# Graph attention: the maxima at segment ends brought to the nodes in float32, with a ScalarE copy out of PSUM

## The diff under test

The segment-end product becomes a float32 product, with the float32 one-hot `OH` as weights and the masked maxima themselves (5 or H+1 columns) moving. Three DVE operations per step go (`join_seg`, `split_seg`, `rest_of_seg`), and so does ACT's second one-hot, `OHB`. What PE leaves in PSUM is copied to `segout`, which now has two buffers, by ACT, behind the exponentials and ahead of the one-hots. The list `closing` is written in another order: `attend` first, then `chunk_max`, `seg_rhs`, `new_max`, `sum_scores`, `split_max`, `take_sums`, `rest_of_max`, `weigh`. A semaphore that three operations of DVE shared becomes three; the last waits of a layer also ask for the copies.

```diff
-        OHB = [spare[RING // 2 + i // 2][:, i % 2 * 256:(i % 2 + 1) * 256].bitcast(BF16) for i in range(RING)]
...
-        segrhs = sb("segrhs", [P, 3 * CH * 5])
-        segout = sb("segout", [P, CH * 5])
+        segrhs = sb("segrhs", [P, CH * 5])
+        segout = [sb(f"segout{i}", [P, CH * 5]) for i in range(2)]
...
                         act.activation(wt[:, :, C], fall[:, 0:KH], ACT.Exp, scale=-1.0).then_inc(S["weight"], 1)
+                    if on(s + 2):
+                        act.wait_ge(S["seg_max"], s + 3)
+                        act.copy(segout[u % 2][:, 0:CH * (H + 1)], bank(5, CH * (H + 1))).then_inc(S["seg_out"], 1)
+
                     held(act, S["onehot"], s + AHEAD)
...
                     held(act, S["scattered"], s)
-                    act.activation(OHB[(u + AHEAD) % RING], far, ACT.Relu, scale=-1.0, bias=1.0)
                     act.activation(OH[(u + AHEAD) % RING][:, :], far, ACT.Relu, scale=-1.0,
                                    bias=1.0).then_inc(S["onehot"], 1)
...
                     if on(s + 2):
                         pe.wait_ge(S["onehot"], s + 3)
-                        pe.wait_ge(S["seg_parts"], s * 3 + 9)
+                        pe.wait_ge(S["seg_rhs"], s + 3)
                         held(pe, S["seg_out"], s + 2)
                         for c in range(CH):
-                            m = pe.matmul(seg_max[:, c * 3 * (H + 1):(c + 1) * 3 * (H + 1)],
-                                          OHB[(u + 2) % RING][:, c * P:(c + 1) * P],
-                                          seg_parts[:, :, c * (H + 1):(c + 1) * (H + 1)], start=True, stop=True)
+                            m = pe.matmul(seg_max[:, c * (H + 1):(c + 1) * (H + 1)],
+                                          OH[(u + 2) % RING][:, c * P:(c + 1) * P],
+                                          segrhs[:, c * (H + 1):(c + 1) * (H + 1)], start=True, stop=True)
                         m.then_inc(S["seg_max"], 1)
...
-                def join_seg(s, u):
-                    dve.wait_ge(S["seg_max"], s + 1)
-                    dve.tensor_reduce(by_chunk(segout[:, 0:CH * (H + 1)]),
-                                      seg_max.rearrange("p (c k h) -> p c h k", c=CH, k=3), AX.X,
-                                      ALU.add).then_inc(S["seg_out"], 1)
...
-                    so = by_chunk(segout[:, 0:CH * (H + 1)])
+                    so = by_chunk(segout[u % 2][:, 0:CH * (H + 1)])
                     dve.wait_ge(S["seg_out"], s + 1)
...
-                def split_seg(s, u):
...
-                def rest_of_seg(s, u):
...
-                closing = [(join_seg, 1), (seg_rhs, 2), (attend, 3), (split_seg, 2), (chunk_max, 1), (rest_of_seg, 2),
-                           (sum_scores, 3), (new_max, 1), (take_sums, -1), (split_max, 1), (weigh, 0), (rest_of_max, 1)]
+                closing = [(attend, 3), (chunk_max, 1), (seg_rhs, 2), (new_max, 1), (sum_scores, 3), (split_max, 1),
+                           (take_sums, -1), (rest_of_max, 1), (weigh, 0)]
```

More of the change, by code:

```diff
@@ L307, in build @@
         GAT = [sems(f"gat {l} edges", "projected", "summed", "leaky", "attended", "score",
-                    "score_t", "scanned", "scan_back", "seg_parts", "seg_max", "seg_out", "chunk_max",
-                    "max_drop", "kept",
-                    "far", "scale", "max_parts", "max_of_edge", "edge_max", "delta", "fall", "weight", "weighted", "rescaled", rows=3)
+                    "score_t", "scanned", "scan_back", "seg_rhs", "seg_max", "seg_out", "chunk_max",
+                    "new_max", "max_drop", "kept",
+                    "far", "scale", "max_split", "max_rest", "max_of_edge", "edge_max", "delta", "fall", "weight", "weighted", "rescaled", rows=3)
                for l in range(3)]
@@ L998, in sum_weighted, with body @@
                     m.then_inc(S["scattered"], 1)
-                def body(s, u, S=S, H=H, C=C, KH=KH, project=project, sum_weighted=sum_weighted, max_parts=max_parts,
-                         seg_parts=seg_parts):
+                def body(s, u, S=S, H=H, C=C, KH=KH, project=project, sum_weighted=sum_weighted, max_parts=max_parts):
                     if on(s):
-                        pe.wait_ge(S["max_parts"], s * 3 + 3)
+                        pe.wait_ge(S["max_rest"], s + 1)
                         for c in range(CH):
@@ L1353, in _ @@
                 term = [bank(1), bank(2)]
-                score_t, scan_back, seg_max = bank(3, P, KH), bank(4, KH + CH), bank(5, 3 * CH * (H + 1))
+                score_t, scan_back, seg_max = bank(3, P, KH), bank(4, KH + CH), bank(5, CH * (H + 1))
                 max_of_edge, sums = bank(6, 3 * KH), bank(7, HC)
@@ L1384, in new_max @@
                     dve.tensor_reduce(mnew[:, 0:H], sval[:, 0:KH + H].rearrange("p (c h) -> p h c", c=CH + 1), AX.X,
-                                      ALU.max).then_inc(S["max_parts"], 1)
+                                      ALU.max).then_inc(S["new_max"], 1)
                 def split_max(s, u):
-                    dve.wait_ge(S["max_parts"], s * 3 + 1)
+                    dve.wait_ge(S["new_max"], s + 1)
                     dve.tensor_tensor(mnew[:, H:2 * H], mnew[:, 0:H], high_half(mnew[:, 0:H]),
-                                      ALU.subtract).then_inc(S["max_parts"], 1)
+                                      ALU.subtract).then_inc(S["max_split"], 1)
                 def rest_of_max(s, u):
-                    dve.wait_ge(S["max_parts"], s * 3 + 2)
+                    dve.wait_ge(S["max_split"], s + 1)
                     dve.tensor_tensor(mnew[:, 2 * H:3 * H], mnew[:, H:2 * H], high_half(mnew[:, H:2 * H]),
-                                      ALU.subtract).then_inc(S["max_parts"], 1)
+                                      ALU.subtract).then_inc(S["max_rest"], 1)
                 def max_drop(s, u):
-                    dve.wait_ge(S["max_parts"], s * 3 + 1)
+                    dve.wait_ge(S["new_max"], s + 1)
                     dve.tensor_tensor(mdif[u % 2][:, 0:H], sval[:, KH:KH + H], mnew[:, 0:H],
@@ L1453, in seg_rhs @@
                     dve.tensor_tensor(by_chunk(segrhs[:, 0:CH * (H + 1)]), by_chunk(scan_back, True),
[L1454 to L1467 removed]
+                                      lst[:, :, None].to_broadcast([P, CH, H + 1]), ALU.mult).then_inc(S["seg_rhs"], 1)
                 def take_sums(s, u):
@@ L1503, in _ @@
                 take_sums(STEPS - 1, (STEPS - 1) % RING)
-                for k, more in (("projected", 4), ("onehot", AHEAD),
+                for k, more in (("projected", 4), ("onehot", AHEAD), ("seg_out", 2),
                                 ("score_t", 3), ("scan_back", 2)):
```

12 lines of the change are left out of this document (1 added, 11 removed).

## What the kernel has to compute

```
m = xl[src] + xr[dst] + e
m = jnp.where(m > 0, m, 0.2 * m)
s = jnp.einsum('ehc,hc->eh', m, att)
smax = jax.ops.segment_max(s, dst, num_segments=n)
ex = jnp.exp(s - smax[dst])
den = jax.ops.segment_sum(ex, dst, num_segments=n)
alpha = ex / den[dst]
out = jax.ops.segment_sum(xl[src] * alpha[:, :, None], dst, num_segments=n)
```

## Baseline

| | before |
|---|---|
| median of 3 runs | 8692.02 us (8689.75 to 8706.2) |
| the profiled execution | 8689.93 us |
| its span in the profile | 8688.1 us |
| mean granted TensorE clock | 0.905 of 2.4 GHz |
| busy share of the span: PE, PEld, DVE | 80%, 52%, 60% |
| busy share: ACT, POOL | 39%, 54% |

### Its profile

One profiled execution on the slowest core, in us unless ns is written; L12 is line 12 of the kernel. 1 busy time (PEld: TensorE's weight loads), 2 busy tenths in 40 slices (PEclk: granted clock), 3 DMA queues, 4 the chain that ended last, 5 costly groups with the idle time before them and its releaser, 6 DMA issues.

```text
span 8688.1 us, 176408 instructions
## 1 busy us (share of the span) xinstructions
PE 6968.6 (80%) x43345; PEld 4531.6 (52%) x43346; DVE 5188.9 (60%) x16617; ACT 3361.2 (39%) x10389; POOL 4700.8 (54%) x5386
## 2 busy tenths in 40 slices
PE   4999999986777777887777877778678787677775
PEld 2444448974445444444444445555555555455554
DVE  5888884113112211222112259999989999889999
ACT  1000113012222211111111147777677777666665
POOL 0000000006777577776777757766477766477773
PEclk9999999998999978888788889998888999899998
DMA  1000118652333322222222223333233333233332
GB/s 46 8 30 37 47 53 331 252 189 75 87 88 91 84 59 59 60 60 57 59 60 60 60 63 92 92 86 84 65 92 92 86 86 85 68 91 92 90 89 59
DMA packets 501752, 731.61 MB, mean 84 GB/s; under 512 B 128746, under 2 KB 406593, under 8 KB 485012
## 3 DMA queue, kind: packets, MB, share of 16 engines
q1 hardware_dynamic: 350484, 414.14, 14.5%
q0 software_dynamic: 150528, 308.58, 13.4%
HBM read 597.78 MB, written 124.32 MB: 83 GB/s over the span
## 4 chain that ended last, share of the span: by engine, by line
DVE 19%; issue 16%; POOL 12%; PE 9%; DMA 7%; DVEq 2%; POOLq 1%; SPq 0%; ACT 0%; ACTq 0%
POOL rows_and_onehots L545 12%; DMA rows_and_onehots<-node_table,idx 6%; DVE w L1413 3%; DVE ps L1424 3%; PE ps L984 2%; PE ps L995 1%; PE ps L920 1%; PE ps L987 1%; DVEq L1269 1%; DVE sval L1406 1%; DVE hr L1480 1%; DVE mnew L1384 1%; DVE mnew L1395 1%; DVE mnew L1390 1%; DVE segrhs L1461 1%
## 5 line engine op out<-in xcount | busy, mean ns | idle before, releaser
L545 POOL DMA_INDIRECT rows_and_onehots<-node_table,idx x4704 | 4552.0, 968 | 1496.6 <-issue 1162.8
L1292 DVE TENSOR_TENSOR agg<-agg,ps 128x128 f32 x660 | 190.1, 288 | 2229.7 <-PE ps L808 2221.6
L540 POOL COPY idx<-src_g 128x8 int32 (+1 forms) x594 | 131.4, 221 | 2327.3 <-DMA node_table<-hr 2247.7
L680 ACT ACTIVATE w<-ps 128x512 f32<-128x512 f32 x663 | 396.0, 597 | 2511.3 <-PE ps L920 2511.3
L920 PE MATMUL ps<-rows_and_onehots,ident 128*128 x1326 | 859.7, 735 | 614.4 <-POOLq L555 612.5
L808 PEld LDWEIGHTS ps<-rows_and_onehots,w 128*128 128x128 f32 x5280 | 785.0, 219 | 466.9 <-issue 397.9
L984 PE MATMUL ps<-w_L_gnn_We,hr 128*128 128x512 f32 x1344 | 874.0, 737 | 74.0 <-DMA w<-turned_onehots_bf 39.9
L757 ACT ACTIVATE hr<-iota_d,dloc 128x128 f32<-128x128 f32 x2724 | 860.1, 386 | 1.5 <-ACT xrb L725 0.9
L912 PE MATMUL ps<-w_L_conv_edge,ea 65*128 65x512 f32 x1326 | 823.6, 707 | 31.5 <-DMA ea<-in_ea 24.8
L808 PE MATMUL ps<-rows_and_onehots,w 128*128 128x128 f32 x5280 | 825.9, 306 | 1.9 <-issue 1.9
L987 PEld LDWEIGHTS ps<-xrb,w 128*128 128x128 bf16 x8064 | 573.8, 106 | 468.5 <-issue 468.5
(11 more groups left out here) (229 smaller groups left out, 11507.0 us busy)
## 6 DMA issues: line engine op xcount, KB each, us to landing
w<-turned_onehots_bf SPq DMA_DIRECT2D x672, 128.0 KB
rows_and_onehots<-node_table,idx POOLq DMA_INDIRECT x4704
hr<-in_ea SPq DMA_DIRECT2D x672, 64.0 KB
w<-adjacency_turned SPq DMA_DIRECT2D x26, 1600.0 KB, 7.4
adjacency<-rows_and_onehots SPq DMA_DIRECT2D x25, 1600.0 KB, 5.2
adjacency_turned<-rows_and_onehots SPq DMA_DIRECT2D x25, 1600.0 KB, 12.7
rows_and_onehots<-adjacency_turned SPq DMA_DIRECT2D x24, 1600.0 KB, 7.7
turned_onehots_bf<-w SPq DMA_DIRECT2D x224, 128.0 KB, 1.8
```

What stands on the lines that cost most here:

```text
L545: pool.indirect_dma_start(out=G[q][:, (i % CH) * D:(i % CH + 1) * D], out_offset=None, in_=table[:, :], in_offset=bass.IndirectOffsetOnAxi ...
```

## Expected

DVE's own operation sequence was taken to set most steps. Saving .28 us in 2 x 220 steps and .22 in 220 gave 171 us, PE's loads charged nothing: 8689.93 - 171 = 8519 us, range 8440 to 8625.

## Measured

New time over old: 0.9932, so faster.

The changed kernel takes 8639.17 us (median of four runs, 8637.34 to 8640.53) where the kernel before, on the same chip, takes 8695.45 (8689.75 to 8706.2). The ratio is 0.9932, with an interval of 0.992 to 0.9944: about 59 us, 0.7%, faster. The forecast was 8519; the result lies above the range's upper end of 8625.

What follows compares the result with a forecast made beforehand.

Steps and rivals of the forecast that it cites:

- The register load stayed: On DVE, `load_steps` still stands ahead of `weigh`, so its 150.5 us of idle time were left in.
- ACT's shortening: ACT loses a one-hot (.53 a step), gains a copy (.19): about .3 shorter, by itself giving nothing.
- the rival of the slower loop through ACT: Copy waits for a slow PE, ACT holds DVE, DVE holds PE: 8921 us at a granted clock of .66; chance .05.
- POOL's cap of 254 us: POOL's row fetching, 1032 us a layer, caps the saving at 96 + 101 + 57 = 254 us.
- I take .03, since that is a wait of the same kind in the same list: On DVE, `new_max` was to start .03 us behind the end of `chunk_max`, as `rest_of_seg` did behind `split_seg`.
- .10 to .34 a step: Bounds on DVE's saving per step, from the largest dependent waits to none; .28 was taken.
- I therefore charge nothing for the 52: PE's loads need 528 us against 476 of idle time left; the shortfall was left uncharged, expecting fewer clock falls.
- the cover: PE's idle time, 547.4 + 99.9 = 647 us, less DVE's 171, was to hide the loads' 528 us.
- expected it to get rare: A PE that waits less should see fewer clock falls, each avoided giving back up to 1.7 us of PE's time.
- PE's case (73 saved): Rival: PE becomes the bound, clock stays .92, loads cost 574 us; only 73 us saved, 8617 us; chance .24.
- the case of the dependent waits (66 saved): Rival: dependent waits on DVE cut the saving to .10 a step or less (66 us, 8624); chance .06 for nothing.

Runs made afterwards that it cites:

- e3: Changed kernel with DVE, first in `closing`, copying the placed maxima out of PSUM and ACT's copy and its wait removed: 8648.38 us, ratio 0.9933.
- e13: Changed kernel with `new_max` behind `sum_scores`, register load behind `weigh`, and one float32 product for four (placing of chunks 1 to 3's maxima omitted): 8494.61 us.
- e10: Changed kernel with `new_max` behind `sum_scores` and DVE's register load behind `weigh`, computing everything: 8539.5 us, ratio 0.9814.
- e11: Changed kernel with only the wait on `kept` moved from `new_max` to `chunk_max`: 8604.02 us, ratio 0.9894.
- e12: Changed kernel with eight unread bfloat16 products added on PE ahead of `sum_weighted`, in one step of four: 8582.59 us, ratio 0.9865.
- e2: Changed kernel with one float32 product (two loads) for four (eight loads), leaving out the placing of chunks 1 to 3's maxima: 8581.35 us, ratio 0.9857.
- e4: Kernel before the change with the four float32 products added behind its bfloat16 ones, into PSUM columns nobody reads: 8779.37 us, ratio 1.0081.
- e8: Kernel before the change with DVE's register load (`load_steps`) called behind `weigh` instead of ahead of it: 8616.59 us, ratio 0.99.

## Looking back

### Why the prediction was wrong

**Right in kind.** The gain came from DVE's own sequence: `leak` to `attend` is .71 as worked out, .20 a step. That this sequence sets most steps was read from one of them; about four in ten have the undisturbed length, and one in four carries the register load. The register load stayed (146.9 us of "issue" before `weigh`). ACT's shortening gave nothing by itself, and its copy closes in time: the rival of the slower loop through ACT did not come about, and e3 bounds what passes through that copy at some 30 us. POOL's cap of 254 us was not reached by any kernel: e13, which leaves out part of the work, saved 201, and e10, the best that does all of it, 162.

**First failure: "I take .03, since that is a wait of the same kind in the same list".** It was not of the same kind. `rest_of_seg` waited for one semaphore, `new_max` for two, and the second wait is an instruction of its own in front of it: .10 instead of .03. That instruction stood in the trace of the kernel before (L1383), covered by `sum_scores`; the forecast left it out of its reading. From `attend` to `weigh` nothing is saved instead of .08, and in the third layer the step gave .11 instead of .22: 112 us instead of 171. The text had the right bounds, .10 to .34 a step; the .20 that came lies inside. The code of `new_max` named both waits. e11 shows it: the wait moved, the step fell to 4.39, and 33 us came back.

**Second failure: "I therefore charge nothing for the 52".** The size of the loads was put too high (1.04 us where .86 were measured; PE's busy time rose by 364 us, not 528). Still they cost some 54 to 65 us, and 70 when put into the kernel before. The step that failed is the cover: PE's idle time was set against the loads as a sum over 660 steps. But PE is late in the steps at the lower clock, and 53 of the 86 falls of its clock come within 6 us of a register load, where `weigh` comes .92 late. In the step shown PE is full (3.50 of 3.50 us), and `project` takes nearly twice as long. The eight loads themselves lay at 1.2 GHz in only 13 steps, where they held PE for 1.67 us; in over nine tenths of the steps it was .86 or .87, which in a late step comes on top of the rest. The forecast saw the fall and expected it to get rare when PE waits less: it became rarer, the clock went only from .92 to .94, because the idle time that sets it off, before `weigh`, was left as it was. e12, which fills that very gap, leaves 3 of the 53 falls and gives back 58 us.

**Third: the range.** Its upper end took PE's case (73 saved) and the case of the dependent waits (66 saved) each alone. They do not exclude each other, and both came: 171 - 59 - 54 = 58, where the 54 is the remainder and e2, e12 and e4 are what ties it to PE's loads.

What stays open is how the 54 us divide between the loads themselves and the clock, and how much of it reaches DVE through ACT's copy: e2 (fewer loads, -65) and e12 (better clock, -58) act on the same steps, and the two were not put together without another edit.

### What to carry to other kernels

An engine's idle time covers new work only in the steps where it lies; look at the slowest steps, those behind a stall or at the lower clock, before setting a sum of work against a sum of idle time. When a change shortens an engine's list, look for the dependent pairs that lose the long operation between them, and count the semaphores of the second: put a wait that is long since fulfilled on an operation that stands behind a long one. A stall that a change leaves alone can set off what the change then pays for: e8, which moves only the register load, gained more than the change.

### What was not expected of the hardware

- More work made the kernel faster: 102 us of products into unread columns, put where TensorE waited, raised its granted clock from .94 to .98 and took 58 us off (e12).
- TensorE's clock fell behind a stretch in which it had been busy for 2.72 of 3.40 us; the gap in it was .68 us. A stretch with 2.74 of 3.40 us busy was not followed by a fall.
- A DVE operation that waits for two semaphores had an instruction of 21 ns ahead of it and started .10 us behind its producer's end; with one of the waits moved it started .04 behind (e11). Behind a long operation the same instruction cost nothing (the kernel before).
- A register load, .92 us of idle time on DVE, runs beside the operation ahead of it: behind a .68 us operation about .4 of it is hidden in the end (e8).
